# Block products moved out of the three ticks between two batches of a graph layer

## The chip, the cores and the metric

One NeuronCore of a Trainium2 chip runs the whole program. The metric is the device time of one execution in microseconds (us). Several runs are made, and their median is given.

## What is computed

A graph has 12500 nodes with 128 features each and 212500 directed edges, sorted by target (`dst`); `src` is random. The reference, cut to what matters:

```python
h   = relu(layernorm(x))
msg = relu(h[src] @ W1a.T) @ W1b.T
agg = segment_sum(msg, dst) / max(count, 1)
agg = layernorm(agg) * ln1_g + ln1_b
fx  = layernorm(h + (h - agg) * w) * ln2_g + ln2_b
out = x + relu(concat(fx, agg) @ W2a.T) @ W2b.T
```

The message of an edge depends on its source alone, so relu(h W1a') is computed once for each of the 98 tiles of 128 nodes and kept as a table; the edges then only gather and add rows of it, and W1b is applied to the sums.

## The kernel before

**Start.** The table of messages is made, written to memory ("messages") and also kept on the chip ("mem"), split into three bf16 parts and a column of ones, 385 columns for each tile of nodes (conversion: L1213, L1217, L848, L852).

**Two ways to add an edge.** The 1661 tiles of 128 edges come, after 36 at the start, in 36 batches of 45. In each batch 31 tiles are *chunk tiles*: GpSimd gathers the 128 rows of the messages by an indirect DMA (`gather`, L539), and TensorE multiplies them by a one-hot matrix of targets (`add_tile`, L691), in chunks of 6, 5, 5, 5, 5, 5 tiles; VectorE adds a finished chunk to the running sums (`add_chunk`, L1246). The last tile of every third chunk, up to 64 in all, is a *raw tile*: its message is computed from rows of x fetched early (`raw_stats`, `raw_scale`, `raw_h` L925, `turn_raw` L671, `raw_keep`, `multiply_raw` L675, `raw_relu` L937), so 29 of the 31 tiles are gathered. The other 14 tiles of a batch are *dense*: no row is gathered for them. Instead a sparse matrix of (source node, target) counts is built in `blocks` for the whole batch and multiplied by all 98 tiles of the messages on the chip. A dense tile is built in three thirds of the node tiles, 42 builds a batch: VectorE makes one-hot matrices (`ready_block`, L1229 and L1230, three ticks ahead, in 7 buffers), TensorE multiplies them (`build`, L702, a *block product*, two PSUM buffers), and ScalarE copies the product into `blocks` (`take_block`, L874). TensorE then runs 98 *apply products* of 385 columns (`apply`, L713) into one PSUM bank, `psD`.

**Between two batches.** VectorE sums `psD` (`sum_dense`, L1251 and L1252), TensorE puts the sums in place (`place`, L722 and L723), VectorE adds them (`add_dense`, L1265) and moves the running sums on (`shift`, L1273 and L1274). The first apply product of the next batch waits for `sum_dense`. There is one `psD`.

**Node tiles.** When the sums of a tile of nodes are complete, a chain of small steps on TensorE, ScalarE and VectorE makes its output (`sums` L646 and L647, `agg_stats`, `std_sum` L889, `agg_norm` from L1306, `scale_sum` L893, `turn_agg` L651, ..., `turn_fx` L656, `hidden` L660 and L661, `project` L665, `residual` L1345). Two lanes of buffers are used, four at the end; the first product of a tile waits until the tile before on its lane is through `residual`.

**What sets the order.** Each engine has one written-out list of instructions. All lists are made by one loop over *ticks* p; a tick is one chunk tile. Batch r begins at tick `begins(r)` = 36 + 31 r; below, "tick 5" means the sixth of a batch. What stands in which tick is given by functions that the change touches: `start` (first tick of each node tile), `nodes_at` (which step a tile is at), `raw_at` with the offsets `o ==`, and `build_at`. Apply products stand in ticks 3 to 30 of their own batch, 3 or 4 in each; thirds of the node tiles are applied from ticks 3, 12 and 21, and the last of each is in ticks 12, 21 and 30. `sum_dense` stands in tick 1 of the next batch, `place` in tick 3. Within a tick the lists go: TensorE chunk tile, node steps, raw steps, builds, apply products, `place`; ScalarE node steps, raw steps, copies of blocks; VectorE `add_chunk`, `sum_dense` or `add_dense` and `shift`, node steps, raw steps, one-hots of chunks, one-hots of the builds three ticks on. The engines wait for each other by semaphores alone, so a tick has no fixed length.

Builds before: the first third in ticks 14 to 23 of the batch before, the second in ticks 24 to 30 and 0 to 2, the last in ticks 3 to 12 of the batch itself. In ticks 0 to 2 there are four builds and no apply product.

Of the kernel before, what the change touches and what calls it, by code (L numbers as in the profile page):

```python
# [44 lines left out]
def gnn_kernel(nc, x, src, dst, W1a, W1b, ln1_g, ln1_b, w, ln2_g, ln2_b, W2a, W2b, out):  # L45
# [95 lines left out]
    for r in range(NP - 1):  # L141
        fresh = range(done[r], done[r + 1])
        assert len(fresh) <= 4, (r, len(fresh))
        for i, t in enumerate(fresh):
            start[t] = begins(r + 1) + 6 + i * (9 if len(fresh) > 2 else 14)
            if t > 1:
                start[t] = max(start[t], start[t - 2] + 18)
    T_LAST = begins(NP)
    free = [start[t] + 18 for t in range(done[NP - 1] - 2, done[NP - 1])]
    free = dict(zip((done[NP - 1] % 2, 1 - done[NP - 1] % 2), free)) | {2: T_LAST, 3: T_LAST}  # L150
    after = {}
    for t in range(done[NP - 1], NT):
# [5 lines left out]
        start[t] = max(free[lane[t]], after[t], start[t - 1] + 2)  # L158
        free[lane[t]] = start[t] + 18
    TICKS_ALL = start[NT - 1] + 19  # L160
    before = [None] * NT
    for t in range(NT):
        turn[t] = lane[:t + 1].count(lane[t])
        before[t] = max((i for i in range(t) if lane[i] == lane[t]), default=None)
        assert before[t] is None or start[t] >= start[before[t]] + 18
        assert t == 0 or start[t] > start[t - 1]

    def nodes_at(p):
        return [(t, p - start[t]) for t in range(NT) if 0 <= p - start[t] < 19]

# [6 lines left out]


    def build_of(b):
        return b // (3 * DN), b // DN % 3, b % DN  # L180

    NBUILD = 3 * DN * NP
    build_at = {}
    for b in range(NBUILD):
        r, h, j = build_of(b)
        p = begins(r - 1) + 14 + TICKS // 3 * h + TICKS // 3 * j // DN
        build_at[p] = build_at.get(p, []) + [b]
# [21 lines left out]
    with ExitStack() as ctx:  # L209
# [367 lines left out]
        def _(pe):  # L577
# [148 lines left out]
            with pe.If(flag == 0):  # L726
                for p in range(TICKS_ALL):
# [5 lines left out]
                    for t, o in nodes_at(p):  # L733
                        q = lane[t]
                        if o == 1:
# [5 lines left out]
                            sums(t, q, acc[:, side, at:at + P], cnt[:, side, at:at + P], before[t])  # L741
                        if o == 7:
                            turn_agg(t, q)
                        if o == 12:
                            turn_fx(t, q)
                        if o == 14:
                            hidden(t, q)
                        if o == 16:
                            project(t, q)
                    g, o = raw_at(p)  # L750
                    if o == 6:
                        turn_raw(g)
                    if o == 8:
                        multiply_raw(g)
# [32 lines left out]
        def _(act):  # L787
# [160 lines left out]
            with act.If(flag == 0):  # L948
# [5 lines left out]
                for p in range(TICKS_ALL):  # L954
# [5 lines left out]
                    for t, o in nodes_at(p):  # L960
                        at = t, lane[t], turn[t]
                        if o == 4:
                            std_sum(*at)
                        if o == 6:
                            scale_sum(*at)
                        if o == 8:
                            scale_agg(*at)
                        if o == 9:
                            std_mix(*at)
                        if o == 11:  # L970
                            scale_mix(*at)
                        if o == 13:
                            scale_fx(*at)
                        if o == 15:
                            relu_hidden(*at)
                    g, o = raw_at(p)
                    if o == 3:
                        raw_std(g)
                    if o == 5:
                        raw_h(g)  # L980
                    if o == 7:
                        raw_keep(g)
                    if o == 9:
                        raw_relu(g)
# [28 lines left out]
        def _(dve):  # L1013
# [340 lines left out]
            with dve.If(flag == 0):  # L1354
# [8 lines left out]
                for p in range(-2, TICKS_ALL):  # L1363
                    if p >= 0:
                        s, k = chunk_at.get(p, (0, -1))
                        if k == 1 and s:
                            add_chunk(s - 1)
                        if p == END:
                            add_chunk(NS - 1)
                        for r in range(NP):  # L1370
                            if p == combine_tick(r) + 1:
                                sum_dense(r)
                            if p == combine_tick(r) + 4:
                                add_dense(r)
                                shift(r)
                            if p == combine_tick(r) - 6:
                                ready_spot(r)
                        for t, o in nodes_at(p):
                            at = t, lane[t], turn[t]
                            if o == 3:  # L1380
                                agg_stats(*at)
                            if o == 5:
                                agg_norm(*at)
                            if o == 6:
                                weigh_h(*at)
                            if o == 8:
                                mix_stats(*at)
                            if o == 10:
                                mix_norm(*at)
                            if o == 17:  # L1390
                                residual(*at)
                        g, o = raw_at(p)
                        if o == 2:
                            raw_stats(g)
# [73 lines left out]
```

## Time and profile before

| | |
|---|---|
| median of 3 runs | 1560.92 us (1560.89 to 1562.37) |
| the profiled execution | 1562.49 us, span 1560.6 us |
| TensorE: matmul, weight load | busy 1397.0 us, 1043.9 us |
| VectorE | busy 1160.2 us |
| ScalarE | busy 1107.3 us |
| GpSimd | busy 1133.0 us, 1068.6 of it in 1093 gathers (L539) |
| mean granted TensorE clock | 0.965 of full speed |

The table is from the first and fifth part of the profile's page. The span is the time from the first to the last instruction; the rest of the execution's own time lies around it. A matmul's duration in the records reaches to its modelled end, and the next one starts before that, so a list of back-to-back matmuls is read by the distance from start to start.

### The profile page before, as it was taken

The page shows a single profiled execution, that of the slowest core. Times are in us where ns is not written, and L with a number is a line of the kernel's source. Part 1 is how long each engine was busy: PE and PEld are TensorE (multiplying, and loading weights), DVE is VectorE, ACT ScalarE, POOL GpSimd, SP SyncE. Part 2 cuts the span into 40 slices and gives each one's busy share as a digit, 9 for nine tenths or more (in the row PEclk, how much of TensorE's full clock was granted, in tenths as well). Part 3 has the DMA queues.
Part 4 walks back from the last instruction along what each step waited for, and adds up shares of the span by engine and source line. Part 5 has one row for each costly group of instructions (what it writes and reads, how often), then busy time and mean ns, then how long its engine had stood idle before and what let it go on. Part 6 is the DMA issues. An engine that isn't in the chain of part 4 may idle for free.

```text
span 1560.6 us, 37667 instructions
## 1 busy us (share of the span) xinstructions
PE 1397.0 (90%) x10236; PEld 1043.9 (67%) x10236; DVE 1160.2 (74%) x4881; ACT 1107.3 (71%) x2709; POOL 1133.0 (73%) x1167
## 2 busy tenths in 40 slices
PE   3634999999999999999999999999999999999996
PEld 3533667777667677676777776767767777777774
DVE  5878677776777777777777777777777777777765
ACT  4936677777777777777777777777777777777764
POOL 7778777777777777777777777777777677777772
PEclk9965899999999999999999999999999999999997
DMA  8831122222222222222222222222222222222221
GB/s 215 228 84 43 52 57 66 63 64 57 62 61 57 63 60 56 64 58 62 61 60 59 60 60 59 61 61 59 59 61 60 59 61 62 60 59 63 63 60 37
DMA packets 96981, 105.95 MB, mean 68 GB/s; under 512 B 24262, under 2 KB 78266, under 8 KB 96778
## 3 DMA queue, kind: packets, MB, share of 16 engines
q0 software_dynamic: 37024, 75.90, 18.7%
q1 hardware_dynamic: 59754, 27.67, 6.4%
q8 instruction: 87, 1.43, 0.4%
q14 instruction: 116, 0.95, 0.2%
HBM read 90.66 MB, written 12.82 MB: 66 GB/s over the span
## 4 chain that ended last, share of the span: by engine, by line
PE 73%; DVE 12%; ACT 7%; issue 5%; DVEq 1%; POOL 1%; ACTq 1%; DMA 1%; SPq 0%; POOLq 0%
PE ps L713 33%; PE ps L702 15%; PE ps L691 10%; ACT blocks L874 5%; PE ps L660 2%; PE ps L683 2%; PE ps L646 2%; PE ps L661 1%; PE ps L665 1%; PE ps L610 1%; DVE ones_hot L1230 1%; PE ps L675 1%; DVE nodes L1274 1%; DVE nodes L1273 1%; DVE blocks L1178 1%
## 5 line engine op out<-in xcount | busy, mean ns | idle before, releaser
L539 POOL DMA_INDIRECT gh<-messages,idx x1093 | 1068.6, 978 | 379.0 <-issue 312.1
L874 ACT CAST blocks<-ps 128x396 f32 (+1 forms) x1512 | 774.8, 513 | 314.3 <-PE ps L702 205.9
L713 PE MATMUL ps<-mem,blocks 128*128 128x385 bf16 x3528 | 748.1, 328 | 0.0
L702 PE MATMUL ps<-ones_hot 128*128 128x396 bf16 (+1 forms) x1512 | 448.4, 334 | 68.9 <-ACT blocks L874 46.7
L713 PEld LDWEIGHTS ps<-mem,blocks 128*128 128x128 bf16 x3528 | 345.0, 98 | 185.1 <-issue 2.4
L1230 DVE TENSOR_SCALAR ones_hot<-iota_r,key 128x396 bf16<-128x396 f16 (+1 forms) x1512 | 462.6, 335 | 5.7 <-PE ps L702 5.1
L691 PEld LDWEIGHTS ps<-gh 128*128 128x128 f32 x2314 | 404.6, 195 | 57.8 <-DMA gh<-messages,idx 4.6
L691 PE MATMUL ps<-gh 128*128 128x64 f32 x2314 | 409.3, 261 | 3.7 <-DMA gh<-messages,idx 3.7
L702 PEld LDWEIGHTS ps<-ones_hot 128*128 128x128 bf16 x1512 | 169.0, 116 | 121.2 <-issue 61.0
L1229 DVE TENSOR_SCALAR ones_hot<-iota_l,idx 128x128 bf16<-128x128 bf16 x504 | 136.7, 271 | 2.6 <-PE ps L702 2.1
L1237 DVE TENSOR_TENSOR gh<-iota_n,key 128x320 f32<-128x320 f32 (+1 forms) x223 | 110.3, 495 | 2.4 <-issue 2.1
L683 PEld LDWEIGHTS ps<-gh,ones_b 128*128 128x128 bf16 x1157 | 64.9, 98 | 39.8 <-issue 8.2
L1246 DVE TENSOR_TENSOR nodes<-nodes,ps 128x128 f32 x223 | 63.1, 283 | 23.3 <-PE ps L691 18.6
L683 PE MATMUL ps<-gh,ones_b 128*128 128x64 bf16 x1157 | 71.4, 193 | 9.9 <-DVE nodes L1246 7.8
L1345 DVE TENSOR_TENSOR nodes<-ps,nodes 128x128 f32<-128x128 f32 x96 | 27.8, 289 | 57.4 <-PE ps L665 57.1
L1309 DVE RECIPROCAL small<-small 128x1 f32<-128x1 f32 x98 | 15.6, 159 | 68.5 <-ACT small L889 68.5
L535 POOL DMA_INDIRECT mem<-in_x_dram,idx x54 | 51.6, 956 | 16.5 <-issue 16.5
L1265 DVE TENSOR_TENSOR nodes<-nodes,ps 128x256 f32 x36 | 15.2, 422 | 63.9 <-PE ps L723 63.9
L925 ACT ACTIVATE e_h<-mem,e_sc 128x128 f32<-128x128 f32 x64 | 31.7, 495 | 38.2 <-DVE e_sc L1286 38.2
L903 ACT ACTIVATE nodes<-ps,vec 128x128 f32<-128x128 f32 x96 | 43.9, 458 | 14.7 <-PE ps L651 14.7
L912 ACT ACTIVATE nodes<-ps,vec 128x128 f32<-128x128 f32 x96 | 44.3, 462 | 7.4 <-PE ps L656 7.4
L660 PE MATMUL ps<-nodes,w_T 128*128 128x128 f32 x192 | 43.7, 310 | 6.5 <-ACT nodes L912 6.4
(201 smaller groups left out, 1525.4 us busy)
## 6 DMA issues: line engine op xcount, KB each, us to landing
gh<-messages,idx POOLq DMA_INDIRECT x1093, 3.3
nodes<-in_x_dram SPq DMA_DIRECT2D x95, 64.0 KB
out_dram<-nodes SPq DMA_DIRECT2D x95, 64.0 KB
mem<-in_x_dram SPq DMA_DIRECT2D x13, 448.0 KB
messages<-mem SPq DMA_DIRECT2D x12, 448.0 KB, 3.6
messages<-blocks SPq DMA_DIRECT2D x2, 448.0 KB, 3.1
mem<-in_x_dram,idx POOLq DMA_INDIRECT x54
gh<-in_src_dram SPq DMA_DIRECT2D x1, 768.0 KB
```

What stands on the lines that cost most here:

```text
L535: nc.gpsimd.indirect_dma_start(out=x_src[:, g, :], out_offset=None, in_=x, in_offset=bass.IndirectOffsetOnAxis(ap=index, axis=0)).then_inc ...
L539: return nc.gpsimd.indirect_dma_start(out=gat[:, s % 4, k * D:(k + 1) * D], out_offset=None, in_=table, in_offset=bass.IndirectOffsetOnAxi ...
L660: nc.tensor.matmul(pT[q], W2fT, fT[q], start=True, stop=False)
L683: nc.tensor.matmul(psC[s % 2], ones_b[:, :], hot_b[:, s % 4, k, :], start=k == 0, stop=k == n - 1)
L691: last = nc.tensor.matmul(psS[s % 2], gat[:, s % 4, k * D:(k + 1) * D], hot[:, s % 4, k, :], start=k == 0, stop=k == n - 1)
L702: nc.tensor.matmul(psA[b % 2][:, 0:n], low[:, j, :], R[:, b % NSEL, 0:n], start=True, stop=True).then_inc(built, 1)
L713: last = nc.tensor.matmul(psD, A[:, hi, 0:DCOL], parts[:, hi, 0:3 * D + 1], start=hi == 0, stop=hi == NT - 1)
L874: nc.scalar.copy(A[:, hi0:hi1, ds(at, DWIN)], psA[b % 2][:, 0:n].rearrange("p (i c) -> p i c", c=DWIN)).then_inc(taken, 1)
L1229: nc.vector.tensor_scalar(low[:, j, :], iota_l[:, :], key_low[:, at:at + 1], None, ALU.is_equal)
L1230: nc.vector.tensor_scalar(R[:, b % NSEL, 0:(hi1 - hi0) * DWIN], iota_r[:, hi0 * DWIN:hi1 * DWIN], key[:, at:at + 1], None, ALU.is_equal).t ...
L1237: nc.vector.tensor_tensor(hot[:, s % 4, 0:n, :], win.unsqueeze(1).broadcast_to([P, n, WIN]), key[:, a:a + n].unsqueeze(2).broadcast_to([P, ...
L1246: nc.vector.tensor_tensor(both[:, side, :, ds(at, WIN)], both[:, side, :, ds(at, WIN)], psSC[s % 2], ALU.add).then_inc(sums_set, 1)
```

## The change

The blocks of a batch are built in 9 ticks a third instead of 10, with none in ticks 0 to 2 and 12: the first third in ticks 13 to 21 of the batch before, the second in 22 to 30, the last in 3 to 11 of the batch itself. The steps of node tiles and raw tiles are set a tick further apart at places, a node tile takes 21 ticks instead of 19, and `add_dense` with `shift` moves from tick 4 to tick 5. In the list of VectorE the sums of the very last chunk are added after that step instead of ahead of it.

```diff
-                start[t] = max(start[t], start[t - 2] + 18)
+                start[t] = max(start[t], start[t - 2] + 20)
...
-    free = [start[t] + 18 for t in range(done[NP - 1] - 2, done[NP - 1])]
+    free = [start[t] + 20 for t in range(done[NP - 1] - 2, done[NP - 1])]
...
-        free[lane[t]] = start[t] + 18
-    TICKS_ALL = start[NT - 1] + 19
+        free[lane[t]] = start[t] + 20
+    TICKS_ALL = start[NT - 1] + 21
...
-        return [(t, p - start[t]) for t in range(NT) if 0 <= p - start[t] < 19]
+        return [(t, p - start[t]) for t in range(NT) if 0 <= p - start[t] < 21]
...
+    SPAN = (TICKS - 3) // 3
     for b in range(NBUILD):
         r, h, j = build_of(b)
-        p = begins(r - 1) + 14 + TICKS // 3 * h + TICKS // 3 * j // DN
+        p = (begins(r) + 3 if h == 2 else begins(r - 1) + 4 + SPAN * (h + 1)) + SPAN * j // DN
...
# TensorE
-                        if o == 7:
+                        if o == 8:
                             turn_agg(t, q)
-                        if o == 12:
+                        if o == 13:
                             turn_fx(t, q)
-                        if o == 14:
+                        if o == 15:
                             hidden(t, q)
-                        if o == 16:
+                        if o == 17:
                             project(t, q)
                     g, o = raw_at(p)
-                    if o == 6:
+                    if o == 7:
                         turn_raw(g)
-                    if o == 8:
+                    if o == 10:
                         multiply_raw(g)
...
# ScalarE: scale_sum 6 -> 7, scale_agg 8 -> 9, std_mix 9 -> 10, scale_mix 11 -> 12,
# scale_fx 13 -> 14, relu_hidden 15 -> 16; raw_h 5 -> 6, raw_keep 7 -> 8, raw_relu 9 -> 11
...
# VectorE: agg_norm 5 -> 6, weigh_h 6 -> 7, mix_stats 8 -> 9, mix_norm 10 -> 11,
# residual 17 -> 19; raw_stats 2 -> 1
-                        if p == END:
-                            add_chunk(NS - 1)
                         for r in range(NP):
                             if p == combine_tick(r) + 1:
                                 sum_dense(r)
-                            if p == combine_tick(r) + 4:
+                            if p == combine_tick(r) + 5:
                                 add_dense(r)
                                 shift(r)
                             if p == combine_tick(r) - 6:
                                 ready_spot(r)
+                        if p == END:
+                            add_chunk(NS - 1)
```

The comment lines in it stand for pairs of lines that only change a number of the kind shown.

## Rows read from the trace of the kernel before

**Rows 1.** Windows: busy us (instructions) of each engine from 400 to 1480 us.
```profile
400.00:1480.00 1080.00, 1027.21 (x7627) 760.45 (x7625) 813.81 (x3496) 795.72 (x1988) 789.63 (x816) 1.00 0.23 60
```

**Rows 2.** Timeline, TensorE, end of a batch: start us, us, engine, line; L713 is apply.
```profile
730.27 0.82 PE L713 MATMUL ps<-mem,blocks 128*128 128x385 bf16 x4
...
732.91 0.33 PE L702 MATMUL ps<-ones_hot 128*128 128x396 bf16 x1 [0.51 <-ACT blocks L874]
...
733.60 0.33 PE L702 MATMUL ps<-ones_hot 128*128 128x396 bf16 x1 [0.19 <-DVE ones_hot L1230]
...
734.43 0.32 PE L702 MATMUL ps<-ones_hot 128*128 128x384 bf16 x1 [0.33 <-DVE ones_hot L1230]
735.20 0.32 PE L702 MATMUL ps<-ones_hot 128*128 128x384 bf16 x1 [0.45 <-DVE ones_hot L1230]
735.36 0.66 PE L713 MATMUL ps<-mem,blocks 128*128 128x385 bf16 x3
```

**Rows 3.** Timeline, TensorE, another end of a batch: last and first apply products.
```profile
807.20 0.82 PE L713 MATMUL ps<-mem,blocks 128*128 128x385 bf16 x4
...
812.00 0.66 PE L713 MATMUL ps<-mem,blocks 128*128 128x385 bf16 x3
```

**Rows 4.** Waits from 400 to 1480 us: waiting line, releaser, us in total, times, longest.
```profile
ACT blocks L874 <- ACT blocks L874: 72.2, 366, 0.6
POOL gh L539 <- PE ps L691: 60.9, 62, 2.7
...
ACT e_h L925 <- DVE e_sc L1286: 30.4, 25, 1.4
...
PE ps L702 <- ACT blocks L874: 25.6, 73, 0.6
...
PE ps L702 <- DVE ones_hot L1230: 12.6, 42, 0.5
```

**Rows 5.** Line L539, all gathers: ns min/median/max; idle before them in us, times.
```profile
L539 POOL DMA_INDIRECT gh<-messages,idx x1093: 938/944/2145, 87.4 to 1532.1; - x183
...
  issue: 312.1, 1024
  PE ps L691: 65.0, 68
```

**Rows 6.** Timeline, VectorE, around the first of these ends of a batch.
```profile
731.13 0.56 DVE L1251 TENSOR_REDUCE d_sum<-ps 128x128 f32<-128x384 f32 x1 [0.47 <-PE ps L713]
731.60 0.28 DVE L1252 CAST d_cnt<-ps 128x128 bf16<-128x128 f32 x1
...
736.44 0.42 DVE L1265 TENSOR_TENSOR nodes<-nodes,ps 128x256 f32 x1 [1.38 <-PE ps L723]
...
737.56 0.70 DVE L1274 MEMSET nodes<- 128x768 f32 x1
```

**Rows 7.** Timeline, one node tile's chain in the tail: agg_norm, scale_sum, turn_agg.
```profile
1548.18 0.34 DVE L1306 SCALAR_TENSOR_TENSOR nodes<-ps,mv,spread 128x128 f32<-128x128 f32 x1
...
1548.83 0.46 ACT L893 ACTIVATE nodes<-ps,small 128x128 f32<-128x128 f32 x1 [0.39 <-DVE small L1311]
...
1549.34 0.48 PE L651 MATMUL ps<-ident,nodes 128*128 128x128 f32 x1 [1.35 <-ACT nodes L893]
```

**Rows 8.** Timeline, ScalarE and TensorE: the raw tile's chain after the shift.
```profile
738.58 0.49 ACT L925 ACTIVATE e_h<-mem,e_sc 128x128 f32<-128x128 f32 x1 [1.30 <-DVE e_sc L1286]
...
739.13 0.33 PE L671 MATMUL ps<-ident,e_h 128*128 128x128 f32 x1 [0.29 <-ACT e_h L925]
```

**Rows 9.** The page's fifth part, copies of blocks: busy us, mean ns | idle before.
```profile
L874 ACT CAST blocks<-ps 128x396 f32 (+1 forms) x1512 | 774.8, 513 | 314.3 <-PE ps L702 205.9
```

**Rows 10.** Timeline of the tail: sums and residual of the last node tile.
```profile
1541.42 0.63 PE L646 MATMUL ps<-w_T,nodes 128*128 128x128 f32 x2
...
1557.30 0.29 DVE L1345 TENSOR_TENSOR nodes<-ps,nodes 128x128 f32<-128x128 f32 x1 [1.18 <-PE ps L665]
```

More of the change, by code:

```diff
@@ L164, in gnn_kernel @@
         before[t] = max((i for i in range(t) if lane[i] == lane[t]), default=None)
-        assert before[t] is None or start[t] >= start[before[t]] + 18
+        assert before[t] is None or start[t] >= start[before[t]] + 20
         assert t == 0 or start[t] > start[t - 1]
     def nodes_at(p):
-        return [(t, p - start[t]) for t in range(NT) if 0 <= p - start[t] < 19]
+        return [(t, p - start[t]) for t in range(NT) if 0 <= p - start[t] < 21]
     def sums_after(t):
@@ L963, in _ @@
                             std_sum(*at)
-                        if o == 6:
+                        if o == 7:
                             scale_sum(*at)
-                        if o == 8:
+                        if o == 9:
                             scale_agg(*at)
-                        if o == 9:
+                        if o == 10:
                             std_mix(*at)
-                        if o == 11:
+                        if o == 12:
                             scale_mix(*at)
-                        if o == 13:
+                        if o == 14:
                             scale_fx(*at)
-                        if o == 15:
+                        if o == 16:
                             relu_hidden(*at)
@@ L978, in _ @@
                         raw_std(g)
-                    if o == 5:
+                    if o == 6:
                         raw_h(g)
-                    if o == 7:
+                    if o == 8:
                         raw_keep(g)
-                    if o == 9:
+                    if o == 11:
                         raw_relu(g)
@@ L1381, in _ @@
                                 agg_stats(*at)
-                            if o == 5:
+                            if o == 6:
                                 agg_norm(*at)
-                            if o == 6:
+                            if o == 7:
                                 weigh_h(*at)
-                            if o == 8:
+                            if o == 9:
                                 mix_stats(*at)
-                            if o == 10:
+                            if o == 11:
                                 mix_norm(*at)
-                            if o == 17:
+                            if o == 19:
                                 residual(*at)
                         g, o = raw_at(p)
-                        if o == 2:
+                        if o == 1:
                             raw_stats(g)
```

## The prediction

> **What bounds the kernel now.** I read three views, in this order. First the windows [rows 1]: from 400 to 1480 us TensorE is busy 1027 of 1080 us at the full clock, and no other engine is above 814. GpSimd makes 816 gathers there, 29 a batch, so the window holds 28.1 batches of 38.4 us. TensorE's list is what the others follow.
>
> Its 95% hides stalls, though. In the timeline of the end of a batch [rows 2] four apply products last 0.82 us and three 0.66, so they start 0.16 apart while a single record lasts 0.33. Every wait shown behind such a record is 0.16 us longer in truth. The last apply product of the batch starts at 730.76 (730.27 and three times 0.16) and the first of the next at 735.36, 4.60 us later; at another boundary it is from 807.69 to 812.00, 4.31 us [rows 3]. Inside the first, four block products stand behind waits of 0.51, 0.19, 0.33 and 0.45 us [rows 2], with 4 x 0.16 added 2.12 us. That is the stall that the change aims at: without apply products between them, the blocks come at the pace of the one-hots and the copies (0.69, 0.83 and 0.77 us apart). In the whole window TensorE's block products wait 73 times for ScalarE and 42 times for VectorE, 38.2 us together [rows 4], 4.1 waits a batch, which is about the number seen in this one boundary. So outside the boundaries blocks are hardly waited for, at 1.4 blocks a tick.
>
> The skill bears on this: the Trainium skill (Perfetto Trace Analysis, Identifying the Most-Contended Engine) says that matmul busy time is a bad measure of how close a kernel is to its limit, and LDWEIGHTS a better one. The trace agrees [rows 1]: weight loads are busy 760 of 1080 us. By the busy time alone no more than 53 us could be won in the window.
>
> Third, the gathers. They wait for TensorE 60.9 us in the window [rows 4] and 65.0 us, 68 times, in the whole run [rows 5]. Each gather also has 312.1/1024 = 0.305 us of issue before it, which a wait contains too, so true waiting is 65.0 - 68 x 0.305 = 44 us. The gathers never stop otherwise. Whatever TensorE gains, the run can't become shorter by more than about 44 us unless a gather itself becomes shorter. TensorE and GpSimd are 1 to 1.5 us a batch apart.
>
> **The change, part by part.** All of it is per batch, TensorE's time.
>
> *A, the boundary.* TensorE's own work in the 4.60 us is 4.60 - 2.12 = 2.48 us. The four blocks of ticks 0 to 2 go, 4 x 0.16 = 0.66, which leaves 1.82: chunk tiles, node products, the two blocks of tick 3. What is late next is a chain through `sum_dense`. It starts 0.37 us after the last apply product starts (730.76 to 731.13) and its second instruction ends at 731.88, at +1.12 [rows 6]. The apply products wait for that alone, and 1.82 us of work covers it. But where a batch has a third node tile, that tile now starts in tick 26 instead of 24, and its `agg_norm` stands in tick 1 of VectorE, behind `sum_dense`; `scale_sum` follows in tick 2 and `turn_agg` in tick 3, ahead of that tick's blocks and apply products. From `agg_norm` to `scale_sum` takes 0.65 us and from there to `turn_agg` 0.51 [rows 7]. So `turn_agg` comes at 1.07 + 0.65 + 0.51 = 2.23 us, and with its own 0.11 and two blocks of 0.16 the first apply product at 2.67. By the rule that places node tiles, 23 of 35 boundaries have such a tile. Gain: 4.60 - 2.67 = 1.9 us at 23, 4.31 - 1.82 = 2.5 us at 12, mean 2.1.
>
> *B, the four blocks elsewhere.* 0.66 us comes back in other ticks. A less B: 1.45 us.
>
> *C, the raw tile.* `raw_scale` (tick 4) stands behind `shift` (also tick 4) on VectorE. The shift starts its last memset at 737.56 for 0.70 us [rows 6], ScalarE waits 1.30 us for the raw tile's scale in front of `raw_h`, and TensorE then waits for `raw_h` [rows 8], 0.29 + 0.16; the next block waits behind ScalarE too. ScalarE's wait occurs 25 times in the window, 30.4 us [rows 4]. With the shift in tick 5 and `turn_raw` in tick 7 this goes. Bounds 0 and 1.0 us; I take 0.5, near the one wait shown.
>
> *D, VectorE after the boundary.* What goes ahead of the shift now is a tick more of its list, and the one-hots for ticks 8 on are queued behind it. VectorE waits for `place` ahead of `add_dense` 1.38 us here [rows 6]; 814/(28.1 x 31) = 0.93 us of its work a tick [rows 1] fits into that, but TensorE also arrives about 1.9 us sooner. The list from `sum_dense` to the end of the shift took 731.13 to 738.26, less 1.38 of waiting 5.75 us; with a tick more it ends 6.7 us after `sum_dense` starts, and TensorE reaches tick 8 some 8 us after. Cost between 0 and 0.9 (one tick of VectorE's work wholly exposed); I take 0.3.
>
> *E, denser blocks.* In ticks 13 to 30 there are now 28 blocks instead of 24. A copy takes 0.513 us [rows 9] and, if the next copy follows at once, 72.2/366 = 0.20 us until its own writes are through [rows 4]. 28 such serial copies are 19.9 us; the rest of ScalarE's work is 795.7/28.1 - 42 x 0.513 = 6.8 us a batch [rows 1, 9], 3.9 of it in these 18 ticks: 23.8 us at worst. The ticks have 18/31 of 38.4 = 22.3 us now. So it costs between 0 (other steps stand between the copies and hide the 0.20) and 1.5 us; I take 0.5.
>
> Sum: 1.45 + 0.5 - 0.3 - 0.5 = 1.15 us a batch. By the bounds it is from -0.95 to 2.45. It counts in 32 batches: in the last four all 31 tiles are gathered (the 64 raw tiles are used up), 31 x (0.968 + 0.305) = 39.5 us for GpSimd (0.968 is 789.6 us for 816 gathers [rows 1]), so there the gathers set the end already and what was gained earlier just stays gained. 32 x 1.15 = 37 us, below the 44 of the gathers.
>
> *F, the tail.* The last node tile's sums start at 1541.42 and its residual at 1557.30 [rows 10]. It shares a lane with the last tile of the batch before, which now starts two ticks later and whose `mix_norm` falls behind `add_dense`, `shift` and the last chunk. Its sums come later by the two small VectorE steps and the hand-overs of `agg_norm` to `turn_agg`, 1.2 us by [rows 7], up to two such stretches; on the other hand fewer steps of other tiles then stand between its own. Between 0 and +4; I take +1.5. The start, up to the first apply product, holds the same 28 blocks in another order: 0, within 2 either way.
>
> The profiled execution took 1562.5 us, so 1562.5 - 37 + 1.5 = 1527.0, and the median of the runs lies 1.6 below that execution: 1525 us.
>
> **Rivals.**
> (1) *The gathers take over.* If the sum is 1.4 a batch or more, GpSimd never waits: 1562.5 - 44 + 1.5 - 1.6 = 1518 us, and nothing of the rest shows. For it: A alone is 1.45. Against: D and E have to be about nothing. The Trainium skill (SBUF — State Buffer, SBUF: two separate sides) says that VectorE in a two-port mode and GpSimd lock each other out of a shared port pair. The trace leans that way: a gather takes 944 ns in the median and up to 2145 [rows 5]. By that rule the floor would rise where VectorE's instructions come closer together; their number stays, so I leave 44.
> (2) *The dense ticks eat most.* D and E at their bounds in part (together 1.6 instead of 0.8) and C at 0.2: 0.05 to 0.5 a batch, 1545 us at 0.5. For it: ScalarE's and TensorE's work are close. Against: [rows 4] has hardly a wait outside the boundary.
> (3) *Slower: pairs of blocks.* 15 ticks of a batch then hold two blocks, against 12. The second of a pair needs the copy of the block two before. If ScalarE were one copy behind all along, each pair would wait; the smallest wait of this kind shown is 0.19 us [rows 2], 15 x 0.19 = 2.85 against A - B + C = 1.95: 0.9 us a batch slower, 29 us, 1590. It decides from 0.13 us a pair. Against: the pairs of now don't wait outside the boundary.
> (4) *Nothing*: the gain at the boundary is given back as a wait of the same length for `sum_dense`. That would need 4.6 us from a chain that I count at 2.7.
>
> **How the numbers follow.** Forecast (1.15 a batch, 1520 to 1537): 0.48. Rival 1: 0.17. Rival 2: 0.20. Rival 3: 0.11. No change: 0.04. Within 0.2% is within 3.1 us, about what can be told from no change; faster has the first three, 0.85 less 0.01 for the edge of rival 2. The range goes from just under the floor of the gathers, 1515, to 1552, a gain of 0.3 a batch, inside rival 2; about 1 in 5 is left out, nearly all of it above.
>
> **What would show it.** Right: no L702 between a batch's last L713 and the tile of tick 3; 2.5 to 2.8 us from apply product to apply product where L651 is between them, and L651 waiting there for L893; about 1.8 elsewhere. POOL's waits for L691 down from 65 us to under 30; under 20 would be rival 1, with TensorE waiting for gathers. C: the idle time of L925 for L1286 gone. E wrong, or rival 3: L702's waits for L874 up from 25.6 us in the window. D wrong: L702 waiting for L1230 in ticks 8 to 10. My forecast is wrong if the boundary takes over 3.5 us, or if a gather's mean moves from 0.97 us.

## The result: 1.4% slower, and the profile after

The changed kernel takes 1582.6 us (median of 4 runs, 1581.4 to 1584.3) against 1560.9 before, a ratio of 1.014 (95% interval 1.0122 to 1.0157). The prediction was 1525 us, 36 us faster; the kernel became slower instead. The profiled execution takes 1582.94 us, with a span of 1581.0.

The wait between two batches did get shorter, about as forecast. Timeline of the changed kernel, TensorE, VectorE and ScalarE, end of the batch that [rows 2] shows (all its lines are two lower in the file, so L715 is apply, L704 the block product, L876 the copy of a block, L653 `turn_agg`, L895 `scale_sum`):

```profile
743.30 0.66 PE L715 MATMUL ps<-mem,blocks 128*128 128x385 bf16 x3
...
744.00 0.56 DVE L1253 TENSOR_REDUCE d_sum<-ps 128x128 f32<-128x384 f32 x1 [0.93 <-PE ps L715]
...
744.47 0.28 DVE L1254 CAST d_cnt<-ps 128x128 bf16<-128x128 f32 x1
744.67 0.34 DVE L1308 SCALAR_TENSOR_TENSOR nodes<-ps,mv,spread 128x128 f32<-128x128 f32 x1
...
745.31 0.46 ACT L895 ACTIVATE nodes<-ps,small 128x128 f32<-128x128 f32 x1 [1.02 <-DVE small L1313]
...
745.82 0.33 PE L653 MATMUL ps<-ident,nodes 128*128 128x128 f32 x1 [0.54 <-ACT nodes L895]
745.99 0.49 PE L704 MATMUL ps<-ones_hot 128*128 128x384 bf16 x2
...
746.31 0.66 PE L715 MATMUL ps<-mem,blocks 128*128 128x385 bf16 x3
```

From the last apply product's start (743.30 and two times 0.16) to the next one it is 2.69 us, with `sum_dense`, `agg_norm`, `scale_sum` and `turn_agg` one behind the other. Before it was 4.60 [rows 2]. Over batches 5 to 31, by the starts of all apply products, it is 2.68 us at 18 boundaries with a `turn_agg` in between and 2.32 at 9 without, against 4.52 and 4.41 before. At each of the 9 the first apply product waits for `sum_dense`, which VectorE reaches late. In one of them the last apply product starts at 510.15:

```profile
509.66 0.82 PE L715 MATMUL ps<-mem,blocks 128*128 128x385 bf16 x4
...
511.76 0.55 DVE L1253 TENSOR_REDUCE d_sum<-ps 128x128 f32<-128x384 f32 x1
...
512.65 0.66 PE L715 MATMUL ps<-mem,blocks 128*128 128x385 bf16 x3 [0.37 <-DVE d_cnt L1254]
```

`sum_dense` starts 1.61 us after the last apply product starts; the prediction counted on 0.37.

The gain was taken back elsewhere, among other places in ticks 13 and 14. TensorE in the changed kernel:

```profile
759.58 0.33 PE L693 MATMUL ps<-gh 128*128 128x64 f32 x2
759.74 0.50 PE L704 MATMUL ps<-ones_hot 128*128 128x396 bf16 x2
760.08 0.65 PE L715 MATMUL ps<-mem,blocks 128*128 128x385 bf16 x3
760.57 0.33 PE L693 MATMUL ps<-gh 128*128 128x64 f32 x2
760.74 0.28 PE L653 MATMUL ps<-ident,nodes 128*128 128x128 f32 x1
760.86 0.33 PE L704 MATMUL ps<-ones_hot 128*128 128x396 bf16 x1
761.51 0.33 PE L704 MATMUL ps<-ones_hot 128*128 128x396 bf16 x1 [0.32 <-ACT blocks L876]
761.67 0.82 PE L715 MATMUL ps<-mem,blocks 128*128 128x385 bf16 x4
```

and ScalarE beside it:

```profile
760.19 0.49 ACT L876 CAST blocks<-ps 128x396 f32 x1 [0.97 <-PE ps L704]
760.87 0.49 ACT L876 CAST blocks<-ps 128x396 f32 x1 [0.19 <-ACT blocks L876]
761.55 0.51 ACT L876 CAST blocks<-ps 128x396 f32 x1 [0.18 <-ACT blocks L876]
762.24 0.49 ACT L876 CAST blocks<-ps 128x396 f32 x1 [0.18 <-ACT blocks L876]
```

Four blocks are asked for in two ticks. A copy that follows a copy comes 0.68 us after it: 0.49 us and 0.19 until its own writes are through. The fourth product needs the buffer that the second copy empties (760.87 to 761.36), while TensorE stands ready at 761.02; it starts at 761.51. The record shows 0.32 us of waiting, the true one is 0.49. A batch now has 15 ticks with such a pair of block products, 12 before. By the starts of all block products in batches 5 to 30, the second products of the pairs together wait 2.61 us a batch in the changed kernel and 0.98 us before.

Waits of the changed kernel from 400 to 1480 us (waiting line, releaser, us in total, times, longest):

```profile
ACT blocks L876 <- PE ps L704: 139.1, 249, 1.5
ACT blocks L876 <- ACT blocks L876: 99.9, 509, 0.5
...
POOL gh L541 <- PE ps L693: 69.3, 66, 2.6
...
PE ps L704 <- ACT blocks L876: 22.6, 84, 0.6
...
PE ps L704 <- DVE ones_hot L1232: 2.7, 11, 0.4
```

Against [rows 4]: ScalarE waits for its own copies 509 times instead of 366, and GpSimd for TensorE 69 us instead of 61. But the row that should have shown the trouble, block products waiting for copies, went *down* from 25.6 to 22.6 us. Two things hide waits in it. Each listed wait of a matmul behind another is 0.16 us too short, since the modelled end reaches that far past the next possible start. And idle times below 0.15 us aren't listed, so a true wait of up to 0.31 us is missing altogether. Of the 2.61 us of pair waits 1.2 are missing in this way, of the 0.98 us before 0.2. Besides, the row before also held the waits of the boundary, which are gone.

Where the 20 us of the profiled execution are, by the starts of the chunk tiles: the first batch begins 2.5 us later (161.4 against 158.9), batches 0 to 4 add 5.0, batches 5 to 31 add 13.8 (0.51 a batch), the last four give 1.9 back, and the tail from the last chunk tile to the last residual is 1.3 longer.

Means of batches 5 to 30, us, by the same starts; the last column is the distance from a batch's last apply product to the next one's first, mean of the 27 boundaries ahead of batches 5 to 31:

| kernel | a batch | its ticks 0 to 4 | its ticks 5 to 30 | boundary |
|---|---|---|---|---|
| before | 38.50 | 6.11 | 32.39 | 4.48 |
| changed | 39.02 | 4.61 | 34.41 | 2.56 |
| steps_only | 38.14 | 5.97 | 32.16 | 4.20 |
| split_only | 37.91 | 5.70 | 32.21 | 3.94 |
| after_split | 37.89 | 4.43 | 33.46 | 2.46 |
| steps_split | 37.69 | 5.56 | 32.13 | 3.69 |
| raw_split | 37.05 | 5.64 | 31.41 | 3.93 |
| raw_split_empty | 37.62 | 4.30 | 33.32 | 2.08 |

The changed kernel gains 1.50 us in ticks 0 to 4 and loses 2.02 in the rest. The other kernels are those of the experiments below.

### The profile page after: what moved, and what is told of

The parts are those of the page before. It is cut to its first block, busy times and chain, and to the rows that moved or that the text cites. A ratio compares the mean times of both kernels' runs of the same rounds, so it can differ in the third digit from the quotient of the medians.

```text
span 1581.0 us, 37668 instructions
## 1 busy us (share of the span) xinstructions
PE 1412.1 (89%) x10236; PEld 1023.5 (65%) x10236; DVE 1156.3 (73%) x4881; ACT 1114.0 (70%) x2709; POOL 1142.2 (72%) x1167
## 4 chain that ended last, share of the span: by engine, by line
PE 51%; ACT 19%; DVE 16%; issue 8%; ACTq 2%; DVEq 2%; DMA 0%; SPq 0%
PE ps L715 21%; ACT blocks L876 14%; PE ps L704 11%; PE ps L693 7%; DVE ones_hot L1232 3%; PE ps L662 2%; PE ps L685 2%; PE ps L663 1%; PE ps L648 1%; ACTq L876 1%; PE ps L612 1%; PE ps L667 1%; PE ps L677 1%; ACT nodes L900 1%; DVE blocks L1180 1%
## 5 line engine op out<-in xcount | busy, mean ns | idle before, releaser
L876 ACT CAST blocks<-ps 128x396 f32 (+1 forms) x1512 | 776.2, 513 | 319.3 <-PE ps L704 179.6
L715 PE MATMUL ps<-mem,blocks 128*128 128x385 bf16 x3528 | 745.4, 327 | 3.5 <-DVE d_cnt L1254 3.5
L704 PE MATMUL ps<-ones_hot 128*128 128x396 bf16 (+1 forms) x1512 | 463.3, 333 | 62.5 <-ACT blocks L876 48.2
L715 PEld LDWEIGHTS ps<-mem,blocks 128*128 128x128 bf16 x3528 | 343.5, 98 | 186.5 <-issue 8.7
L693 PEld LDWEIGHTS ps<-gh 128*128 128x128 f32 x2314 | 392.0, 195 | 54.3 <-DMA gh<-messages,idx 2.5
L693 PE MATMUL ps<-gh 128*128 128x64 f32 x2314 | 400.8, 262 | 2.1 <-DMA gh<-messages,idx 2.1
L704 PEld LDWEIGHTS ps<-ones_hot 128*128 128x128 bf16 x1512 | 170.8, 117 | 153.1 <-issue 94.1
L1231 DVE TENSOR_SCALAR ones_hot<-iota_l,idx 128x128 bf16<-128x128 bf16 x504 | 133.3, 264 | 6.5 <-PE ps L704 6.3
L1336 DVE RECIPROCAL small<-small 128x1 f32<-128x1 f32 x98 | 15.7, 160 | 92.0 <-ACT small L910 89.4
L900 ACT ACTIVATE nodes<-nodes,small 128x128 f32<-128x128 f32 x96 | 46.9, 489 | 22.4 <-DVE small L1339 22.0
L895 ACT ACTIVATE nodes<-ps,small 128x128 f32<-128x128 f32 x96 | 44.3, 462 | 23.5 <-DVE small L1313 22.3
L886 ACT ACTIVATE nodes<-nodes,nm_all,rs_all 128x128 f32<-128x128 f32 x96 | 47.1, 490 | 1.1 <-DMA nodes<-in_x_dram 1.1
```

The costliest lines, as they stand in the source:

```text
L693: last = nc.tensor.matmul(psS[s % 2], gat[:, s % 4, k * D:(k + 1) * D], hot[:, s % 4, k, :], start=k == 0, stop=k == n - 1)
L704: nc.tensor.matmul(psA[b % 2][:, 0:n], low[:, j, :], R[:, b % NSEL, 0:n], start=True, stop=True).then_inc(built, 1)
L715: last = nc.tensor.matmul(psD, A[:, hi, 0:DCOL], parts[:, hi, 0:3 * D + 1], start=hi == 0, stop=hi == NT - 1)
L876: nc.scalar.copy(A[:, hi0:hi1, ds(at, DWIN)], psA[b % 2][:, 0:n].rearrange("p (i c) -> p i c", c=DWIN)).then_inc(taken, 1)
L900: nc.scalar.activation(z2[q], mixed[q], ACT.Identity, scale=small[:, q, 6:7], bias=small[:, q, 1:2]).then_inc(u_z2, 1)
L1231: nc.vector.tensor_scalar(low[:, j, :], iota_l[:, :], key_low[:, at:at + 1], None, ALU.is_equal)
```

## Experiments

Each was timed in 3 rounds against the kernel before on the same chip. The kernel before measured 1560.9 us at first and 1562.5 to 1563.9 on these chips, so the ratios are what is compared; 0.01 is 16 us.

| kernel | ratio (95%) |
|---|---|
| changed kernel | 1.014 (1.0122 to 1.0157) |
| builds_only | 1.019 (1.0171 to 1.0208) |
| after_old_first | 1.012 (1.0103 to 1.0137) |
| steps_only | 0.993 (0.9913 to 0.9946) |
| after_split | 0.990 (0.9884 to 0.9918) |
| split_only | 0.988 (0.9860 to 0.9893) |
| steps_split | 0.983 (0.9815 to 0.9848) |
| raw_split_empty | 0.983 (0.9814 to 0.9847) |
| after_split_shift6 | 0.979 (0.9778 to 0.9811) |
| raw_split | 0.976 (0.9742 to 0.9774) |
| after_half_copy | 0.978 (0.9764 to 0.9796) |
| before_half_copy | 0.976 (0.9740 to 0.9772) |
| short_apply | 0.974 (0.9719 to 0.9752) |

### The change in two halves

builds_only, on the kernel before:

```diff
+    SPAN = (TICKS - 3) // 3
-        p = begins(r - 1) + 14 + TICKS // 3 * h + TICKS // 3 * j // DN
+        p = (begins(r) + 3 if h == 2 else begins(r - 1) + 4 + SPAN * (h + 1)) + SPAN * j // DN
```

> The kernel before with the new places of the block builds alone (thirds in ticks 13 to 21, 22 to 30, 3 to 11); node and raw steps, add_dense and shift stay where they were. Theory 1, density: 14 blocks in 9 ticks make pairs of block products wait for ScalarE's copies, 1.7 us a batch more than before by the trace, and that alone makes the changed kernel slower. Then this kernel is slower than before, 1570 to 1590 us. Theory 2, the shifted steps: with a node tile two ticks longer and the third tile of a batch in tick 26, TensorE waits for transposes (turn_agg in tick 3, turn_fx in tick 8) and the new places of the builds are a gain by themselves. Then this kernel is faster than before, 1530 to 1550 us.

Measured: 1594.1 us, ratio 1.019: slower, as theory 1 has it, and 4 us beyond its range.

steps_only, on the changed kernel:

```diff
-        p = (begins(r) + 3 if h == 2 else begins(r - 1) + 4 + SPAN * (h + 1)) + SPAN * j // DN
+        p = begins(r - 1) + 14 + TICKS // 3 * h + TICKS // 3 * j // DN
```

> The changed kernel with the old places of the block builds (blocks in ticks 0 to 2 again, 10 ticks a third); all new offsets of node and raw steps, 20 ticks between tiles of a lane, add_dense in tick 5. Theory 1 (density of blocks costs): the raw tile's wait is gone and nothing is added, 0.3 to 0.6 us a batch less, 1540 to 1552 us. Theory 2 (the new steps cost): slower than before, 1570 us or more.

Measured: 1552.4 us, ratio 0.993, at the upper edge of theory 1's range. Of the two theories the first holds: the new places of the builds cost 30 us, the new steps bring 11, and their sum, 19, is near the 22 of the whole change. Whether they cost through pairs that wait for copies, the next runs ask. The late start belongs to the builds too: batch 5 begins at 355.4 us in builds_only and 355.1 in the changed kernel, but at 347.2 in steps_only and 347.6 before.

### What the copies cost

after_half_copy, on the changed kernel (before_half_copy is the same edit on the kernel before):

```diff
-                nc.scalar.copy(A[:, hi0:hi1, ds(at, DWIN)],
-                               psA[b % 2][:, 0:n].rearrange("p (i c) -> p i c", c=DWIN)).then_inc(taken, 1)
+                half = (hi1 - hi0) // 2
+                nc.scalar.copy(A[:, hi0:hi0 + half, ds(at, DWIN)],
+                               psA[b % 2][:, 0:half * DWIN].rearrange("p (i c) -> p i c", c=DWIN)).then_inc(taken, 1)
```

> The changed kernel with ScalarE copying only half of the columns of each block (the rest of the counts is left out). Theory 1: the pairs of block products wait for ScalarE's copies, so nearly all of their 2.6 us a batch goes and the gathers take over: 1520 to 1535 us. Theory 2: the waits are in the chains of the node tiles, of which a shorter copy changes little: above 1560 us.

> The kernel before with ScalarE copying only half of the columns of each block (the rest of the counts is left out). If copies are what bounds the batch in both kernels, both fall to the floor of the gathers and this one ends where after_half_copy did, 1522 to 1532 us. If they cost only where builds are dense, it stays above 1550 us.

Measured: 1528.2 and 1524.3 us, 0.978 and 0.976. With shorter copies the changed kernel loses 56 us and the one before 38, and they end almost together. So the length of the copies costs time in both, and in the changed one more. What is left is the floor set by the gathers, the time that GpSimd needs for them alone; it is shown further down.

### Pairs, or load?

Half a copy relieves both a pair and the engine as a whole. after_split leaves all of ScalarE's work and only moves, in TensorE's list, the second block product of a tick:

```diff
-                    for b in build_at.get(p, ()):
+                    blocks_here = build_at.get(p, [])
+                    for b in blocks_here[:1]:
                         build(b)
                     r, his = applies_at(p)
                     for hi in his:
                         apply(r, hi)
+                    for b in blocks_here[1:]:
+                        build(b)
```

> The changed kernel with one edit in TensorE's list: where a tick has two block products, the second is issued behind the tick's apply products instead of right behind the first. Number, ticks and every other list stay the same. Theory 1a, pairs: block products wait because two follow each other within 0.16 us while ScalarE's copy of the block two before isn't through; some 0.6 us of apply products between them hide that. Of the 2.6 us a batch in such waits 1.5 or more go: 1520 to 1540 us. Theory 1b, load: with 28 serial copies in 18 ticks ScalarE is behind whatever the order within a tick: the wait moves to another place, 1565 to 1582 us.

Measured: 1546.8 us, ratio 0.990: 24 parts in a thousand, 37 us, below the changed kernel; 7 us short of theory 1a's range, but 18 us away from the load theory's. TensorE in ticks 13 and 14 of the same batch, split:

```profile
742.39 0.33 PE L704 MATMUL ps<-ones_hot 128*128 128x396 bf16 x1
742.56 0.66 PE L715 MATMUL ps<-mem,blocks 128*128 128x385 bf16 x3
743.05 0.33 PE L704 MATMUL ps<-ones_hot 128*128 128x396 bf16 x1
743.22 0.33 PE L693 MATMUL ps<-gh 128*128 128x64 f32 x2
743.38 0.28 PE L653 MATMUL ps<-ident,nodes 128*128 128x128 f32 x1
743.50 0.33 PE L704 MATMUL ps<-ones_hot 128*128 128x396 bf16 x1
743.67 0.82 PE L715 MATMUL ps<-mem,blocks 128*128 128x385 bf16 x4
744.33 0.33 PE L704 MATMUL ps<-ones_hot 128*128 128x396 bf16 x1
```

and ScalarE, whose copies are as serial as before:

```profile
742.84 0.49 ACT L879 CAST blocks<-ps 128x396 f32 x1 [0.82 <-PE ps L704]
743.52 0.49 ACT L879 CAST blocks<-ps 128x396 f32 x1 [0.19 <-PE ps L704]
744.19 0.51 ACT L879 CAST blocks<-ps 128x396 f32 x1 [0.18 <-ACT blocks L879]
744.88 0.49 ACT L879 CAST blocks<-ps 128x396 f32 x1 [0.18 <-ACT blocks L879]
```

In the ticks shown the copies are 0.68 us apart in both kernels. No block product shows a wait here: three or four apply products (0.5 to 0.7 us) stand between the two of a tick.

steps_split is the same edit on steps_only, split_only on the kernel before.

> The new steps with the old places of the builds (steps_only) and the same split of pairs. By theory 1a its pairs wait little (0.5 us a batch between block and block by the trace), so 5 to 15 us less than steps_only: 1537 to 1548 us. By 1b no change: 1552 us. Slower than 1552 would say that a block product behind the apply products makes ScalarE wait instead.

> The kernel before with the second block product of a tick issued behind that tick's apply products, and nothing else. If pairs are what costs in every kernel of this family, the waits between block and block of the kernel before (0.85 us a batch, ticks 3 and 10) go: 16 us less as between steps_only and steps_split, some 1546 us. If splitting pays only with the new steps, 1558 us or more.

Measured: 1536.4 us (0.983), half a microsecond below the range, and 1544.8 us (0.988), both 16 to 19 us below the kernel they start from. Pairs cost in every member of the family. The split brings back 37, 19 and 16 us, where the waits of pairs, times 32, were 84, 31 and 25: 44% of them in the changed kernel and some 60% in the other two. The rest didn't come back as time; what took its place isn't shown.

The split also helps the kernel before, so compare like with like. Without it the changed kernel is 22 us slower than the kernel before; with it in both, 0.990 against 0.988, they are within 4 us of each other, and their intervals overlap. The pairs thus explain 18 of the 22 us of slowdown. They don't explain why the 36 us of gain that were forecast are missing with pairs split as well.

### Which of the new steps

raw_split, on split_only: the new offsets of the raw tiles (`raw_stats` 1, `raw_h` 6, `turn_raw` 7, `raw_keep` 8, `multiply_raw` 10, `raw_relu` 11), the new place of the very last chunk's sum, and

```diff
-                            if p == combine_tick(r) + 4:
+                            if p == combine_tick(r) + 5:
                                 add_dense(r)
                                 shift(r)
```

> The kernel before with the split and with the new steps of the raw tiles and add_dense and shift in tick 5, but the node tiles' steps as before (19 ticks a tile, third tile in tick 24). Step C of the prediction says that all the gain of the new steps is here (the raw tile no longer behind the shift) and that the longer node tiles cost (turn_agg in tick 3): then below steps_split, 1525 to 1534 us. If the longer node tiles carry part of the gain, above it: 1540 us or more.

Measured: 1526.1 us, ratio 0.976. The raw steps with the later shift bring 19 us (0.988 to 0.976), and steps_split, which has the longer node tiles beside them, is 11 us slower. So the half "steps" of the change is a gain of 19 and a loss of about 11. raw_split is also the fastest of the kernels that leave nothing out, 38 us below the kernel before.

### Empty ticks, once pairs are split

raw_split_empty is raw_split with the diff of builds_only.

> raw_split with the new places of the builds (none in ticks 0 to 2). It asks what empty ticks are worth once pairs don't wait and the third node tile isn't compressed across the boundary. Step A says 1.9 to 2.5 us less 0.66 at each boundary; so even half of it brings the floor of the gathers: 1520 to 1528 us. Rival: what TensorE gains there it waits for later, because ScalarE and VectorE idle in these ticks and are then short of time in the other 28: same as raw_split or up to 12 us slower.

Measured: 1537.7 us, ratio 0.983: 11 us slower than raw_split. The rival holds: the ticks 0 to 4 take 1.34 us a batch less, the other 26 take 1.91 more. Of these 1.91 us, 0.50 are the three more block products that now stand there (the fourth went to tick 4); the other 1.4 are waits that weren't there before. By the distances from start to start they grow by 0.4 us a batch in tick 24, 0.3 in tick 15, 0.25 in tick 20 and 0.2 in tick 5; in tick 4 another 0.4 us eats into the gain of the boundary. Tick 4 waits for one-hots of VectorE, tick 20 is `hidden` waiting for ScalarE, and tick 24 waits for copies:

```profile
1316.52 0.33 PE L703 MATMUL ps<-ones_hot 128*128 128x396 bf16 x1
...
1316.69 0.33 PE L692 MATMUL ps<-gh 128*128 128x64 f32 x2
...
1317.24 0.33 PE L703 MATMUL ps<-ones_hot 128*128 128x396 bf16 x1 [0.22 <-ACT blocks L878]
```

The product at 1316.52 is the second of tick 23, which the split put behind the apply products; only a chunk tile separates it from the first of tick 24. Each third begins with two ticks of two block products, and ticks 5, 15 and 24 follow these two. So no two block products stand side by side in this kernel, but here TensorE is ready for the second 0.33 us after the first (at 1316.85), still less than the 0.68 us between copies. Emptying the boundary didn't pay with this split; whether it would with the blocks spread evenly was not tried.

### The shift on VectorE

after_split_shift6, on after_split:

```diff
                                 add_dense(r)
-                                shift(r)
+                                if r == NP - 1:
+                                    shift(r)
...
                             if o == 19:
                                 residual(*at)
+                        for r in range(NP):
+                            if p == combine_tick(r) + 6 and r < NP - 1:
+                                shift(r)
```

> after_split with the shift of the running sums in tick 6 behind the node steps instead of in tick 5 ahead of them (but in the last batch). Step D as a wait of the third node tile: turn_fx in tick 8 waits 0.5 us a batch for ScalarE, which waits for mix_norm, which stands behind the shift on VectorE. If so, 0.3 to 0.5 us a batch less: 1531 to 1539 us against 1547. If turn_fx is late because its tile's turn_agg was (0.4 us in tick 3), no change: 1545 to 1549 us.

Measured: 1532.2 us, ratio 0.979, 17 us below after_split (0.990) by the ratios. The wait that goes is this one, here in the changed kernel: the shift's memset (L1276), `mix_norm` behind it (L1336, L1339), `scale_mix` (L900), `turn_fx` (L658):

```profile
751.11 0.70 DVE L1276 MEMSET nodes<- 128x768 f32 x1
...
752.06 0.15 DVE L1336 RECIPROCAL small<-small 128x1 f32<-128x1 f32 x1
752.25 0.16 DVE L1339 SCALAR_TENSOR_TENSOR small<-mv,small 128x1 f32<-128x1 f32 x1
...
752.44 0.49 ACT L900 ACTIVATE nodes<-nodes,small 128x128 f32<-128x128 f32 x1 [1.06 <-DVE small L1339]
...
753.08 0.30 PE L658 MATMUL ps<-ident,nodes 128*128 128x128 f32 x1 [0.50 <-ACT nodes L900]
```

ScalarE stands still for 1.06 us with copies of blocks queued behind, and TensorE for 0.50 and the hidden 0.16. In tick 8 `turn_fx` waited 0.53 us a batch in after_split and 0.00 in after_split_shift6. The other reading, that `turn_fx` is late because its tile's `turn_agg` was, is out: `turn_agg` still waits 0.4 us in tick 3.

### The start

after_old_first, on the changed kernel:

```diff
+        if r == 0:
+            p = begins(r - 1) + 14 + TICKS // 3 * h + TICKS // 3 * j // DN
         build_at[p] = build_at.get(p, []) + [b]
```

> The changed kernel with the builds of the first batch alone in their old ticks. The changed kernel reaches tick 0 of the first batch 2.6 us later and lies 7.6 us behind at the start of the sixth. If the four blocks that now fall into the start-up phase, beside the splitting of the messages on ScalarE, cause the first of this, the time is 2 to 4 us less: 1579 to 1583 us here. If they also put the gathers or the later batches behind, 6 to 8 us less: 1575 to 1578 us.

Measured: 1581.4 us, ratio 1.012; its interval overlaps that of the changed kernel (1.014). The median is within the first reading's range, but it can't be told from no change. In the trace the first batch begins at 158.4, 3.0 us earlier than in the changed kernel, but batch 5 at 353.9, only 1.1 us earlier, and the span is 1.0 us shorter. So the late first batch is hardly what costs. What is lost by batch 5 belongs to the new places of the builds (355.4 us in builds_only), and mostly to the pairs: in after_split batches 0 to 4 take 5.6 us less than in the changed kernel.

### The floor of the gathers

short_apply, on the kernel before:

```diff
+        psD2 = ps[0:DCOL, 4, D:3 * D + 1]
...
-                last = nc.tensor.matmul(psD, A[:, hi, 0:DCOL], parts[:, hi, 0:3 * D + 1],
+                last = nc.tensor.matmul(psD2, A[:, hi, 0:DCOL], parts[:, hi, D:3 * D + 1],
```

> The kernel before with apply products of 257 columns instead of 385: the high part of the messages is left out of the dense sums, all else is the same. TensorE has some 5 us less work in each batch. If the gathers are the floor, as the prediction has it, the time is 1516 to 1524 us, GpSimd hardly waits for TensorE (under 10 us in all) and TensorE waits for gathers. If ScalarE or VectorE bounds the batch with the block copies, it stays above 1540 us.

This kernel computes the dense sums without the high part of the messages.

Measured: 1522.4 us, ratio 0.974, as expected if the gathers are the floor. The gathers of short_apply over the whole run, idle time before them in us and times:

```profile
L540 POOL DMA_INDIRECT gh<-messages,idx x1093: 940/946/2137, 88.7 to 1496.3; - x183
...
  issue: 332.1, 1090
...
  PE ps L692: 0.6, 2
who waited for it (us, times):
  PEld ps L692: 75.4, 122
```

GpSimd waits 0.6 us for TensorE (65.0 before [rows 5]) and TensorE 75 us for it: now the gathers set the pace. Three kernels with quite different edits, short_apply and the two with half copies, end between 0.974 and 0.978. raw_split is there too, at 0.976; its gathers:

```profile
L539 POOL DMA_INDIRECT gh<-messages,idx x1093: 940/944/2142, 87.4 to 1493.5; - x183
...
  issue: 328.8, 1079
  PE ps L691: 4.0, 13
```

## Why the prediction was wrong, step by step

**A, the boundary: right where a third node tile stands, too good elsewhere.** 2.67 us from apply product to apply product was worked out for a boundary with a third node tile, 2.68 was measured, and the wait is the one named (L895). Such tiles stand at 23 of 35 boundaries, as counted. Without one the prediction had 1.82 and it is 2.32, because `sum_dense` starts late; that it is covered by other work was the part that failed. The mean gain is (18 x 1.84 + 9 x 2.09)/27 = 1.9 us instead of 2.1, and 4.20 - 2.56 = 1.6 against steps_only, so 0.3 of it came with the new steps. B, the 0.66 us of the four blocks elsewhere, wasn't tried alone.

**C, the raw tile: right.** I took 0.5 us a batch; raw_split against split_only gives 19 us, 0.6 a batch, and 0.87 in batches 5 to 30. The edit moves the shift too, so both together have this size. ScalarE's wait of `raw_h` for its scale, 30.4 us [rows 4], has no row in the changed kernel.

**D, the shift: the size was near, the place wrong.** 0.3 us taken, 17/32 = 0.5 shown. I looked for it among the one-hots of ticks 8 to 10. It was the third node tile's `mix_norm`, which the new steps put one tick behind the shift, and from there ScalarE and `turn_fx`. The longer node tiles as such, which I counted only in A, cost some 11 us by the pair raw_split and steps_split; the wait behind the shift is part of this, as the third node tile reaches `mix_norm` behind it only with the new steps.

**E, denser blocks: this step failed.** The prediction took 0.5 us a batch and allowed 1.5. The changed kernel and steps_only differ in the places of the builds alone: the boundary gives 1.64 us, B costs 0.66, and yet a batch is 0.88 longer. So the denser ticks cost 1.64 - 0.66 + 0.88 = 1.9 us. With the pairs split, the same sum for after_split against steps_split is 1.23 - 0.66 + 0.19 = 0.8. So 1.1 of the 1.9 us go when the two products of a tick are set apart.

The prediction compared ScalarE's copies and other work with the length of 18 ticks, found an excess of 1.5 us at worst, and took a third of it. Totals were the wrong thing to compare: after_split makes the same copies, and its E is 1.1 us smaller. The larger part of E in this kernel lies in the order within a tick. With two buffers the second product of a pair needs the copy of the block two before; copies come 0.68 us apart, and a pair asks for them 0.16 us apart.

Rival 3 had this mechanism, with a chance of 0.11, 0.19 us a pair and 1590 us; measured were 2.61/15 = 0.17 us a pair and 1583 us. That its time comes so near is partly luck. It charged all 2.85 us as new, but 0.98 us of such waits were there before, so only 1.6 were new; waits of which it said nothing made up for most of the difference.

Why so little was taken: the prediction read the table of waits as if blocks were hardly waited for outside the boundary, since its 4.1 waits a batch matched the number seen in one boundary. The distances from start to start say 0.98 us a batch of waits within pairs before the change, 0.37 in tick 3, which belongs to the boundary, and 0.46 in tick 10, which doesn't. Most of it was in the table: tick 10 has a listed wait in 20 of 26 batches, for instance this one, in tick 10 of the batch that begins in [rows 2]:

```profile
744.90 0.33 PE L702 MATMUL ps<-ones_hot 128*128 128x384 bf16 x1
745.41 0.32 PE L702 MATMUL ps<-ones_hot 128*128 128x384 bf16 x1 [0.18 <-ACT blocks L874]
```

A match of counts didn't show where the waits were. The Trainium skill (Perfetto Trace Analysis, Identifying the Most-Contended Engine) says that matmul busy time is not a good measure of how close TensorE is to its limit. Here the modelled ends make the listed waits mislead too: in the changed kernel the row of these waits fell to 22.6 us while the pair waits nearly tripled.

**The sum with what was measured.** Forecast: A 2.1, B -0.66, C and D together +0.2, E -0.5, in all 1.15 us a batch. By the traces of batches 5 to 30: A 1.64, B -0.66, the new steps (C, D and the longer node tiles) 38.50 - 38.14 = +0.36, E -1.86, in all -0.52. E is here what closes the balance between the kernels, not a wait measured by itself. Of the 1.7 us between the two sums E is 1.4.

**The gathers' floor: right**, 44 us below the kernel before by the sum and 34 to 41 us in the four kernels nearest it. It wasn't reached here. The prediction also weighed what the Trainium skill (SBUF — State Buffer, SBUF: two separate sides) says, that VectorE in a two-port mode and GpSimd lock each other out of a shared port pair. Little of it shows as a difference between the kernels: the mean gather from 400 to 1480 us takes 785.4/806 = 0.974 us in the changed kernel and 0.968 before, 7 us over the whole run.

**F, the tail: right**, +1.3 us for +1.5, by the two effects named: counted from the last chunk tile the last node tile's sums start 2.8 us later (8.5 against 5.7), and from there to its residual it is 1.5 us shorter (14.4 against 15.9). The start up to the first apply product is within its 2 us (163.8 against 163.0). But batches 0 to 4 then lose 1.0 us each, twice the later rate, and the prediction had one rate for all.

**What emptying is worth.** raw_split_empty is 11 us slower than raw_split, although its boundary is 1.85 us shorter. The boundary's stall was time in which ScalarE and VectorE worked on blocks; taken out of it, this work needs room in the other 28 ticks, and TensorE waits there instead. This reading fits the ticks in which the new waits stand, but no run tests it apart. By the same sum as above E is 1.85 - 0.66 + 0.57 = 1.8 us here, without neighbouring pairs, against 0.8 in after_split. So the order within a tick isn't all of E. Part of the rest, in ticks 5, 15 and 24, follows the ticks where the blocks stand densest.

## What to carry to other kernels

Before work is squeezed out of a stalled stretch, ask which engines work there while the busiest one waits, and where that work goes. With two buffers between a producer and a slower consumer the spacing of the requests matters more than their number: here, moving the second request of a pair behind 0.6 us of other work gave 19 us by itself, and 37 us to the denser schedule. And on an engine whose ends are modelled, measure waits from start to start.

## What the runs showed of the hardware that I hadn't expected

How much a two-buffer hand-off gains from the order of TensorE's list alone: the copies on ScalarE came 0.68 us apart (0.49 us and 0.19 until the writes were through) with and without the split, and the kernel was 37 us faster with it. And how evenly the gathers go: 0.944 to 0.946 us in the median and 0.305 us more before the next (332.1/1090 in short_apply, 312.1/1024 before), in kernels between 1522 and 1583 us.
